# Nine unread products of resident weights ahead of tile 1's first expert projection

## The edit

Before its first projection of tile 1, PE now waits for bank 5 first, then does nine products of expert 0's rounded weights (w10_hi, stationary) with four experts' residual weights (w10_lo, 512 columns) into bank 5, and only then waits for the input. Each of the nine starts the bank anew, and so does the first product of the projection, so nothing reads their result. For expert 0 of tile 0 the waits only change places, with no products added.

```diff
+UNUSED = 9
@@
                 elif name == "h0":
+                    wait_free(pe, b, name, j, t)
                     if j == 0:
-                        pe.wait_ge(split_ready[t], 1)
                         if t == 0:
                             pe.wait_ge(w10_split, 1)
-                    wait_free(pe, b, name, j, t)
+                        else:
+
+                            for _ in range(UNUSED):
+                                pe.matmul(BANK[b], w10_hi[:, 0, :], w10_lo[:, 0:SUBS, :], start=True, stop=True)
+                        pe.wait_ge(split_ready[t], 1)
                     mm3(BANK[b], w10_hi[:, j, :], w10_lo[:, j, :], in_hi[t][:, :],
                         in_lo[t][:, :]).then_inc(full[b], 1)
```

## The computation

```python
x = x + L0_xattn(layernorm(x), ctx)      # 8 heads of 64, softmax over 64 context tokens
x = x + L0_ffn(layernorm(x))             # below
x = x + L1_xattn(layernorm(x), ctx, ctx) # 16 heads of 8
x = x + L1_ffn(layernorm(x))             # 8 experts, 2 chosen, 512 hidden, silu

def L0_ffn(x):                           # 16 experts, 4 chosen
    t = x * rsqrt(mean(x * x) + EPS) * scale
    vals, idx = top_k(t @ gate_w.T + gate_b, 4)
    route = one-hot of idx, weighted by softmax(vals)
    for w1, b1, w2, b2, r in experts:    # every expert runs on every token
        h = t @ w1.T + b1
        acc = acc + r * (swiglu(h) @ w2.T + b2)
    return x + acc
```

## The kernel as it stood

| | |
|---|---|
| time, median of 3 runs (range) | 297.2 us (296.92 to 297.69) |
| time of the profiled execution | 297.01 us |
| its span on the slowest core (core 7) | 295.5 us |
| spans of the 8 cores | 292.9 to 295.5 us |
| mean granted PE clock | 0.983 on cores 3 and 7, 0.988 on the others |
| busy share on core 7: PE, DVE, ACT, POOL | 89%, 71%, 58%, 26% |
| chain that ended last | PE 72%, DVE 11%, ACT 7%, issue 6% |

### One profiled run, no edit

One profiled execution on the slowest core, in us unless ns is written; L12 is line 12 of the kernel. 1 busy time (PEld: TensorE's weight loads), 2 busy tenths in 40 slices (PEclk: granted clock), 3 DMA queues, 4 the chain that ended last, 5 costly groups with the idle time before them and its releaser, 6 DMA issues.

```text
span 295.5 us, 6265 instructions; the slowest of 8 cores (292.9 to 295.5 us)
## 1 busy us (share of the span) xinstructions
PE 262.9 (89%) x1960; PEld 204.5 (69%) x1960; DVE 208.8 (71%) x577; ACT 172.1 (58%) x422; POOL 77.3 (26%) x70
## 2 busy tenths in 40 slices
PE   0798795998999949887999699999999999999995
PEld 0642373545688736656888487777889899999994
DVE  0445775788787888899979877888645867555554
ACT  0665958979866663777766945568524334334330
POOL 1116036485576553523355330000000100000000
PEclk9999999999999985999999999999999999999999
DMA  6999300000000000000000000000000000000001
GB/s 143 296 330 306 133 0 2 0 1 3 1 0 2 1 3 0 1 2 0 2 2 2 2 0 3 0 0 3 2 0 2 1 10 28 0 2 3 1 0 38
DMA packets 2080, 9.81 MB, mean 33 GB/s; under 512 B 240, under 2 KB 384, under 8 KB 1536
## 3 DMA queue, kind: packets, MB, share of 16 engines
q1 hardware_dynamic: 2048, 9.41, 10.3%
HBM read 8.88 MB, written 0.52 MB: 32 GB/s over the span
## 4 chain that ended last, share of the span: by engine, by line
PE 72%; DVE 11%; ACT 7%; issue 6%; DMA 2%; POOL 1%; DVEq 0%; SPq 0%; ACTq 0%; POOLq 0%
PE ps L651 20%; PE ps L440 9%; PE ps L442 8%; PE ps L441 8%; PE ps L566 7%; PE ps L475 4%; DVE x L967 3%; PE ps L518 3%; PE ps L614 2%; DMA ctx_t<-ctxT 2%; PE ps L603 2%; PE ps L594 2%; PE ps L500 2%; DVE mx L774 2%; ACT kp L684 1%
## 5 line engine op out<-in xcount | busy, mean ns | idle before, releaser
L760 ACT ACTIVATE work<-ps 128x512 f32<-128x512 f32 x64 | 38.5, 603 | 62.1 <-PE ps L442 59.9
L651 PEld LDWEIGHTS ps<-w_sb,work 128*128 128x128 f32 x512 | 65.6, 191 | 7.6 <-issue 3.2
L651 PE MATMUL ps<-w_sb,work 128*128 128x128 f32 x512 | 67.4, 276 | 0.3 <-DVE x_in L986 0.3
L975 DVE SCALAR_TENSOR_TENSOR work<-work,ps 128x512 f32<-128x512 f32 x64 | 42.6, 681 | 21.5 <-ACT work L760 21.3
L1039 POOL TENSOR_TENSOR work<-work 128x512 f32<-128x512 f32 x32 | 40.9, 1277 | 43.5 <-ACT work L748 43.5
L967 DVE SCALAR_TENSOR_TENSOR x<-ps,r,x 128x128 f32<-128x128 f32 x128 | 36.0, 344 | 5.8 <-PE ps L566 4.6
L566 PEld LDWEIGHTS ps<-w,work 128*128 128x128 f32 x256 | 32.3, 192 | 9.2 <-issue 7.8
L566 PE MATMUL ps<-w,work 128*128 128x128 f32 x256 | 35.2, 280 | 2.2 <-POOL work L1039 2.2
L745 ACT ACTIVATE work<-work 128x512 f32<-128x512 f32 x32 | 20.3, 634 | 25.6 <-DVE work L954 25.6
L1013 POOL TENSOR_TENSOR rs<-vv,minus_half 128x4 f32<-128x4 f32 (+1 forms) x8 | 9.8, 1222 | 93.8 <-DVE vv L830 92.2
L954 DVE TENSOR_SCALAR work<-ps,packed 128x512 f32<-128x512 f32 x32 | 23.8, 745 | 4.7 <-PE ps L442 4.7
(11 more groups left out here) (135 smaller groups left out, 453.4 us busy)
## 6 DMA issues: line engine op xcount, KB each, us to landing
work<-w SPq DMA_DIRECT2D x1, 2048.0 KB, 17.7
w_sb<-w SPq DMA_DIRECT2D x1, 2048.0 KB, 26.2
work<-w10T SPq DMA_DIRECT2D x1, 1024.0 KB, 11.5
w<-w20T SPq DMA_DIRECT2D x1, 1024.0 KB, 20.2
ex<-qk SPq DMA_DIRECT2D x1, 512.0 KB, 5.6
ctx_t<-ctxT SPq DMA_DIRECT2D x2, 256.0 KB, 8.9
x_in<-x SPq DMA_DIRECT2D x2, 256.0 KB, 10.0
pt<-vo SPq DMA_DIRECT2D x1, 512.0 KB, 7.7
```

Of the source, the lines that this page charges most:

```text
L651: mm = pe.matmul(BANK[yb][:, P * s:P * s + P], s1[:, j % 4, P * s:P * s + P], w21_sb[:, j, :], start=(c == 0 and s == 0), stop=(c == C1 - ...
L760: act.activation(th1[:, j % 2, :], BANK[b], ACT.Tanh, scale=0.5).then_inc(th1_ready[t], 1)
L975: dve.scalar_tensor_tensor(out=s1[:, j % 4, :], in0=th1[:, j % 2, :], scalar=1.0, in1=BANK[hb], op0=ALU.add, op1=ALU.mult).then_inc(free[h ...
```

## On the chip

The edit cost 1.0% of the run time.

With the change the kernel takes 300.27 us (median of 6 runs, 299.8 to 300.49) against 297.23 us (6 runs): ratio 1.0103, 95% interval 1.0089 to 1.0117. It is 3.0 us slower; I had forecast 296.0. One of these runs of the changed kernel, at 300.36 us, and one of the kernel before on the chip of the experiments, at 315.57 us, count as slow runs, in which one half of the chip lags behind the other at a lower clock, and the ratios leave them out.

What follows compares the result with a forecast made beforehand. TensorE waits for the chain to op_lo and could gain 2.5 us, but VectorE allows less: idle 0.95, 0.21 and about 0.1 us, 1.2 to 1.3. Taking 1.2, 297.2 - 1.2 = 296.0 us, range 295.0 to 297.2.

Steps and rivals of the forecast that it cites:

- Where the added work lies: Behind tile 1's transposes: nine products, 2.1 us, run 107.8 to 109.9 and end before op_lo at 110.2; nothing on the path.
- What 2.4 GHz throughout is worth: VectorE's idle time before the third bias step (0.95 us), the first accumulation (0.21) and between (about 0.1): 1.2 to 1.3 us.
- That the clock would hold: After the nine products only idle gaps of 1.3 and some 0.4 us remain; clock expected to stay at 2.4 GHz.
- strongest counter-case: Clock falls in remaining gaps, nine products take 0.43 us each, first projection starts 1 us late: 298.1 us; slower 0.04.
- That a low stretch costs what it is long: Unwritten assumption about the some ten microseconds at 1.2 GHz from about 109.2 us: only a fall avoided or not counts.
- That nothing far behind the change would move: After the first accumulation VectorE and TensorE work back to back, so most of the 1.2 us gain should reach the end.

## Looking back

### Why the prediction was wrong: the clock's fall was moved to a dearer place and joined by a second

The forecast was 296.0 us, 1.2 us under the kernel before, because nine products in TensorE's wait for its input would keep the granted clock at 2.4 GHz. The kernel took 300.27 us against 297.23.

**The main cause.** The nine products closed one wait but left others, and the clock fell in those. Before, every core fell to 1.2 GHz once, at 108.6 to 110.6 us in the trace. With the change every core still fell once at 112.9 to 116.0 us, and three of eight, the ones that ended last, fell again at about 134 us. The second fall is the larger part: with six further unread products put into the 1.65 us wait before the last scores step of tile 0, where it happens, the kernel took 298.03 us in place of about 299.9 (1.0042 and 1.0103 of 296.86, the time of the kernel before on the chip where this ran), and no core fell there. On traced cores the fall makes the part from there to the end 163.1 to 163.2 us long in place of 161.0 to 161.2. What is left over the kernel before, 1.2 us, is the later place of the first stretch: with nine more products in the two waits around which it began, and six in the later one, no core fell at either place, and the kernel took 295.81 us.

**Where the added work lies** was right. The nine products took 2.33 us (2.1 forecast), ended before the input was there, and TensorE then still waited 0.50 us (0.4 forecast). The projection started 3.21 us after the transposes, 3.32 before. No cost of their own shows: with fifteen more products in other waits the kernel took 295.81 us, under the 296.86 of the kernel before on that chip.

**What 2.4 GHz throughout is worth** was right too. The forecast took 1.2 to 1.3 us of VectorE's idle time. With all the waits filled, the first accumulation came 12.03 us after the transposes, 1.26 us sooner than the 13.29 on the slowest core before, and the whole kernel gained 1.05 us (ratio 0.9969, 0.996 to 0.9979). The price is that of the two cores whose clock stayed low for 10.2 us before (3 and 7). On four of the other six, low for 6.8 us, the accumulation came at 12.16 to 12.20 us; the kernel gained because its slowest core did.

**That the clock would hold** is the step that failed. The forecast looked at the wait that was to be filled, named as the idle gaps that remain only 1.3 us and some 0.4 us, and expected the clock to stay up through them. It did not lay out TensorE's timeline once its products ran at full speed. They then end sooner, while the layer norm on VectorE that the next transposes need does not: a wait of 1.34 us appears at 112.2 us which in the kernel before was filled by slow products, and another follows before the query projection (0.73 us on core 7). In the stretch from 112 to 114 us TensorE was busy 0.66 of 2 us, and the clock fell at 114.1 (core 7). With nine more products in just these two waits no core's clock fell from 108 to 121 us. The forecast's strongest counter-case did name the gap before the next transposes, but priced the fall as slow added products that end after the input (298.1 us). They ran at full speed; the fall came behind them.

**That a low stretch costs what it is long** was never written down, but the whole estimate took it for granted that a fall avoided or not is all that counts. Its place counts as much. Before, a low stretch of 6.8 us that began 3.1 us after the transposes (core 0) gave an accumulation at 12.20 us, 0.17 later than with no low clock at all (12.03): TensorE's products in it were slow, but VectorE was busy with its layer norm, bias and routing and waited for none of them. With the change a stretch of the same 6.8 us that began 6.9 us after them (cores 0 and 7) gave 14.01 and 13.96 us, 1.9 to 2.0 later, since the later projections, the query projection and the second-layer products lay in it, and VectorE waited 0.95 and 0.90 us (core 7) for the results of two of those steps. Even 3.4 us at low clock that began 8.5 us after the transposes (core 3) cost 1.1 us, where 3.4 us that began at 6.6 us (a core of the kernel with six further products) cost 0.2.

**That nothing far behind the change would move** failed as well; the forecast had VectorE and TensorE work back to back from there on. The wait of 1.65 us before the last scores step is just as long in both kernels, and in 17 runs of the kernel before (those beside the experiments, without the one of 315.57 us), 136 spans of cores, no core's mean clock was under 0.980 and no span over 295.5 us; with the change the clock was 0.977 on at least two cores of each run. With the first fall cured and this wait left open, the clock fell there on two of eight cores, and the kernel took 297.37 us; with the wait filled as well it took 295.81. The traces suggest that what spared the kernel before was the time at which it came to this wait, counted from the end of its first low stretch. That was 13.5 to 14.7 us on its eight cores and 12.5 to 13.7 with the change, and the three cores that fell again are the three with the shortest, 12.5 to 12.7 us (the next two, at 12.8, kept their clock). No run tests this. The Trainium skill says in "TensorE: Matmul & The Clock Gate", Part 1, that the gate judges activity at free-running times that don't start with the kernel, so that the same kernel changes clock at other moments in other runs. The runs agree: the set of cores at 0.977 is another one in each of the six. The same page of the Trainium skill, in its section "HAM oscillation", warns only of idle gaps longer than any of these waits; here the clock fell around waits of 1.34 and 1.65 us, so that rule and the measurement differ, and the measurement decides.

**What stays open.** Why no traced core of the kernel before falls at 134 us. The time between the end of the first low stretch and the wait sets them apart, as said, but no run varied that time by itself, and with the first fall cured there is no such stretch to count from, yet two cores fell. For the runs that were not traced, mean clocks and spans show only that no core of the kernel before was low for as long as the two stretches of 6.8 us together. What activity exactly keeps the clock up was not measured either, only that these fillings do.

The time is that of the slowest of eight cores. A fall that strikes only some cores, other ones each time, therefore sets the time of nearly every run: with only the first waits filled, six of the eight traced cores kept their clock at the later wait, with spans of 293.1 to 294.1 us, but in each of the eight runs one to four cores had a mean clock of 0.994 or less, the slowest core among them, and the kernel's median was 297.37 us.

### What to carry to other kernels

When work is added to hold TensorE's clock, redraw the engine's timeline at the full clock and list every wait that is then left, also those that slow products used to cover; filling the first wait only moves the fall on, perhaps to where TensorE sets the pace. Before one pays to avoid a low stretch, look at what lies in it: 6.8 us at 1.2 GHz cost 0.2 us where VectorE had work of its own, and 1.9 us where it waited for TensorE's products. With eight cores, count a fall that happens on some cores as one that nearly every run pays for.

### What the runs showed of the hardware that was not expected

With the change the clock fell with short waits only: after waits of 1.34 us ahead of and 0.73 us behind a single projection (core 7, 112 to 116 us) or in the first of them (core 4), and during or at the end of one wait of 1.65 us, when before it came sixteen-row products, transposes and a wait of 0.36 us. The low stretches in these kernels, apart from those in a core's last few microseconds, are 3.4, 6.8 or 10.2 us long. A fall struck 0 of 8, 3 of 8 and 2 of 8 traced cores at a wait of the same length in three kernels (before, with the change, with the first waits filled), and 0 of 16 once six unread products of 512 columns, 1.64 us long, stood in it.
